# Reordering one engine's work at the end of a batch, and an output projection one group later

**Profiler page.** One profiled execution on the slowest core, in us unless ns is written; L12 is line 12 of the kernel. 1 busy time (PEld: TensorE's weight loads), 2 busy tenths in 40 slices (PEclk: granted clock), 3 DMA queues, 4 the chain that ended last, 5 costly groups with the idle time before them and its releaser, 6 DMA issues.

```text
span 2249.7 us, 37488 instructions
## 1 busy us (share of the span) xinstructions
PE 1908.2 (85%) x12790; PEld 1411.6 (63%) x12790; DVE 1331.0 (59%) x2515; ACT 782.1 (35%) x1411; POOL 805.3 (36%) x574
## 2 busy tenths in 40 slices
PE   5999999999999999999999998677976999950850
PEld 3777777777777777777777776435445666630740
DVE  5676766677677677677677676585146555560013
ACT  3445445445444444444444443021101222200210
POOL 3445445444454444553544543160010000026026
PEclk9999999999999999999999998888987999975875
DMA  6011111101011011011011001100020000032844
GB/s 232 20 41 38 38 40 40 47 30 58 29 38 50 29 48 40 29 48 40 29 48 40 29 11 42 45 1 1 0 94 1 1 1 1 1 106 74 255 149 105
DMA packets 51387, 110.54 MB, mean 49 GB/s; under 512 B 9463, under 2 KB 24412, under 8 KB 50702
## 3 DMA queue, kind: packets, MB, share of 16 engines
q1 hardware_dynamic: 42382, 95.38, 13.0%
q0 software_dynamic: 4608, 10.37, 1.8%
q10 hardware_dynamic: 4352, 4.20, 0.6%
HBM read 96.42 MB, written 15.73 MB: 50 GB/s over the span
## 4 chain that ended last, share of the span: by engine, by line
PE 68%; DVE 12%; issue 9%; POOL 5%; ACT 3%; DMA 2%; DVEq 0%; ACTq 0%; POOLq 0%; SPq 0%
PE psum L678 8%; PE psum L654 7%; PE psum L558 6%; PE psum L559 5%; PE psum L560 5%; PE psum L519 5%; PE psum L672 4%; PE psum L602 4%; PE psum L649 4%; PE psum L999 2%; DVE arena L1427 2%; PE psum L1063 2%; PE psum L865 2%; POOL gx_slots L2012 2%; DVE keys_parts L1466 2%
## 5 line engine op out<-in xcount | busy, mean ns | idle before, releaser
L1982 POOL TENSOR_TENSOR arena<-arena 128x1024 f32<-128x1024 f32 x144 | 348.1, 2417 | 167.9 <-ACT arena L1170 167.4
L1427 DVE TENSOR_REDUCE arena<-psum 128x1 f32<-128x512 f32 x400 | 270.1, 686 | 152.5 <-PE psum L602 146.4
L654 PE MATMUL psum<-q_hi,keys_parts 128*128 128x256 f32 (+1 forms) x832 | 291.7, 374 | 0.0
L1170 ACT ACTIVATE arena<-psum 128x512 f32<-128x512 f32 (+1 forms) x416 | 240.4, 595 | 127.4 <-PE psum L654 101.2
L1157 ACT ACTIVATE arena<-arena 128x256 f32<-128x256 f32 (+1 forms) x209 | 87.3, 418 | 523.9 <-DVE arena L1484 523.9
L678 PE MATMUL psum<-arena 128*128 128x256 f32 (+1 forms) x832 | 235.2, 405 | 0.0
L654 PE MATMUL psum<-q_lo,keys_parts 128*128 128x256 f32 (+1 forms) x832 | 213.6, 279 | 0.0
L602 PE MATMUL psum<-keys_parts,q_max 128*128 128x512 f32 (+1 forms) x528 | 198.3, 406 | 2.9 <-DVE arena L1427 2.6
L1971 POOL TENSOR_TENSOR arena<-arena 128x256 f32<-128x256 f32 (+1 forms) x176 | 129.2, 734 | 197.0 <-DVE arena L1489 194.8
L1466 DVE TENSOR_TENSOR keys_parts<-arena,keys_parts 64x512 fp32r<-64x512 f32 (+1 forms) x272 | 155.1, 570 | 67.7 <-ACT keys_parts L1120 63.7
L558 PE MATMUL psum<-w_hi,ctx_hi 128*128 128x512 f32 (+1 forms) x418 | 187.3, 448 | 3.0 <-ACT keys_parts L1120 3.0
(11 more groups left out here) (276 smaller groups left out, 3504.3 us busy)
## 6 DMA issues: line engine op xcount, KB each, us to landing
arena<-in_ctxT SPq DMA_DIRECT2D x48, 512.0 KB, 4.4
arena<-in_ctx SPq DMA_DIRECT2D x48, 512.0 KB, 3.6
arena<-in_w_gu SPq DMA_DIRECT2D x16, 768.0 KB, 8.4
arena<-in_w_dn SPq DMA_DIRECT2D x16, 384.0 KB, 7.1
gx_slots<-zeros SPq DMA_DIRECT2D x1, 4096.0 KB
arena<-gx_slots SPq DMA_DIRECT2D x16, 256.0 KB, 5.3
eo_slots<-arena ACTq DMA_DIRECT2D x16, 256.0 KB, 7.3
arena<-in_w_q SPq DMA_DIRECT2D x1, 2048.0 KB, 8.0
```

The costliest lines, as they stand in the source:

```text
L654: mm = nc.tensor.matmul(sbank[0:n, c, g * 4 * S:(g + 1) * 4 * S], keys_parts[:, 2 * c + g, t * P:t * P + n], part[:, 2 * c + g].rearrange( ...
L1170: nc.scalar.activation(PT[t % 2][0:n, c], sbank[0:n, c], ACT.Exp).then_inc(s["exp_done"], 1)
L1427: ins = nc.vector.tensor_reduce(maxq[:, u:u + 1, q], bank[:, 0:n], AX, ALU.max)
L1982: nc.gpsimd.tensor_tensor(accP[0:n], accP[0:n], PT[t % 2][0:n], ALU.add).then_inc(s["acc_done"], 1)
```

**Old kernel.**

| what | value |
|---|---|
| median of 3 runs | 2255.43 us (2248.79 to 2259.99) |
| profiled execution | 2251.41 us, span 2249.7 us |
| TensorE busy | 1908.2 us, 85% of the span |
| VectorE busy | 1331.0 us, 59% |
| ScalarE, GpSimd busy | 782.1 us (35%), 805.3 us (36%) |
| stretch 1000 to 1200 us, in the loop | TensorE 195.68, VectorE 139.25, ScalarE 97.24, GpSimd 94.33 us busy; granted clock 0.97 |
| stretch 1820 to 1880 us, layer-1 attention | TensorE 54.97, VectorE 30.62, ScalarE 15.00 us busy; granted clock 0.97 |
| one maximum over 512 scores (L1427) | 0.69 us |
| the two reads of the outputs (L1527, L1529) | 0.42 us each |
| output projection of a group (L999) | 64 matmuls in 13.98 us |

**Task.**

```python
# layer 0 cross attention (16 heads of 16), context: (16, 1601, 256)
Q = query @ Wq.T + bq;  K = key_value @ Wk.T + bk;  V = key_value @ Wv.T + bv
attn = softmax(Q K^T / sqrt(16));  x = x + (attn @ V) @ Wo.T + bo
# layer 1 cross attention, on the same context: k = feature_map(kv @ Wk.T)
kv_summary = einsum('bhsd,bhse->bhde', k, v);  k_sum = k.sum(-2)
# layer 1 self attention, 16 heads of 128, 4 groups of keys and values
sq = elu_plus_one(q);  sk = elu_plus_one(k)
kv = einsum('bhsd,bhde->...', sk, v);  qkv = sq @ kv;  norm = sq @ sk.sum(2)
x = x + (qkv / (norm + 1e-6)) @ Wo.T
```

**Modification.** In the loop: the context's fourth chunk is split by ScalarE ahead of the exponentials of tile 12, and by VectorE directly behind the third chunk; the last chunks' keys are subtracted half by half with the diagonal between the halves of chunk 2; the outputs are read out of PSUM behind the first values of the next batch; the maxima are regrouped over tiles 8 to 12 (2, 3, 3, 3, 1 units instead of 3, 3, 2, 2, 2). In layer 1, the output projection of a group runs between the denominators and the numerators of the next group.

```diff
                     [("next", 0, 2), ("next", 0, 3), ("next", 0, 4)],
-                    [("next", 0, 5), ("next", 0, 6), ("next", 0, 7)],
-                    ["denA", ("next", 1, 0), ("next", 1, 1)],
-                    [("next", 1, 2), ("next", 1, 3)],
-                    [("next", 1, 4), ("next", 1, 5)],
-                    [("next", 1, 6), ("next", 1, 7)]]
+                    [("next", 0, 5), ("next", 0, 6)],
+                    [("next", 0, 7), "denA", ("next", 1, 0)],
+                    [("next", 1, 1), ("next", 1, 2), ("next", 1, 3)],
+                    [("next", 1, 4), ("next", 1, 5), ("next", 1, 6)],
+                    [("next", 1, 7)]]
...
# TensorE, layer 1: outputs_of(kh) holds the old loop over "o" unchanged
+                if kh >= 1:
+                    outputs_of(kh - 1)
                 for j in range(B // 2):
                     n = f"n {kh} {j}"
...
                 spread(B // 2 - 1)
-                for j in range(NT // 2):
-                    n = f"o {kh} {j}"
...
+            outputs_of(KVH1 - 1)
...
# ScalarE, loop, tile t
+                    if t == CT - 1:
+                        act.wait_ge(s["vk_filled"], 1 + CT * b + t + 1)
+                        context_high(b + 1, CQ - 1)
                     for c in range(KC):
                         act.wait_ge(s["st_filled"], 1 + 2 * CT * b + 2 * t + c + 1)
...
-                    if t % 4 == 3 or t == CT - 1:
+                    if t % 4 == 3:
...
# VectorE, loop
-            def keys_low(b, q):
+            def keys_low(b, q, halves=(0, 1)):
...
-                for c in range(KC):
+                for c in halves:
...
+                context_low(b + 1, CQ - 1)
                 units(SLOTS_OF[CT - 1])
-                context_low(b + 1, CQ - 1)
                 minus_maximum(0, 8 * b + 8, number(b, ("next", 1, UNITS - 1)))
-                keys_low(b + 1, 2)
+                keys_low(b + 1, 2, (0,))
                 maxima_on_diagonal(b, "diagA", 0, 1 + 2 * CT * b + 2 * PHASE)
-
-                dve.wait_ge(s["pvg_done"], 1 + CT * (b + 1))
-                nc.vector.tensor_tensor(outputs, obank[:, 0:D], factorT, ALU.mult).then_inc(s["ostep"], 1)
-                dve.wait_ge(s["ostep"], 1 + 4 * b + 1)
-                nc.vector.tensor_tensor(outputs, obank[:, D:2 * D], outputs, ALU.add).then_inc(s["o_read"], 1)
+                keys_low(b + 1, 2, (1,))
                 keys_low(b + 1, 3)
...
                 take_values(b + 1, 0)
 
+                dve.wait_ge(s["pvg_done"], 1 + CT * (b + 1))
+                nc.vector.tensor_tensor(outputs, obank[:, 0:D], factorT, ALU.mult).then_inc(s["ostep"], 1)
+                dve.wait_ge(s["ostep"], 1 + 4 * b + 1)
+                nc.vector.tensor_tensor(outputs, obank[:, D:2 * D], outputs, ALU.add).then_inc(s["o_read"], 1)
...
# VectorE, layer 1
+                if kh >= 1:
+                    add_to_x(f"o {kh - 1}")
                 for j in range(B // 2):
                     n = f"n {kh} {j}"
...
-                add_to_x(f"o {kh}")
+            add_to_x(f"o {KVH1 - 1}")
```

More of the change, by code:

```diff
@@ L925, in _, with outputs_of @@
             landed("ln4", 1)
+            def outputs_of(kh):
+                for j in range(NT // 2):
+                    n = f"o {kh} {j}"
+                    bank = V.put(n)
+                    pe.wait_ge(V.emptied, V.room(n))
+                    pe.wait_ge(V.emptied, V.empty(f"n {kh} {2 * j + 1}"))
+                    for i in range(2):
+                        for h in range(G1):
+                            mm = nc.tensor.matmul(bank[:, i * D:(i + 1) * D], attnT[:, h, (2 * j + i) * P:(2 * j + i + 1) * P],
+                                                  w_o1[:, kh * G1 + h, :], start=(i == 0 and h == 0), stop=(h == G1 - 1), skip_group_check=True)
+                    mm.then_inc(V.filled, 1)
             for kh in range(KVH1):
```

**Outcome.** The kernel now needs 0.57% more time.

The changed kernel took 2269.49 us (median of 20 runs, 2259.52 to 2285.71), the kernel before 2255.89 us (median of 20 runs, 2248.31 to 2266.56): a ratio of 1.0057 with a 95% interval of 1.0038 to 1.0075. It is slower by 0.57%, and outside the predicted range. The profiled execution has a span of 2265.6 us, against 2249.7 us.

A forecast was written before the change was run, and what follows sets the result against it. TensorE was taken to bound both stages. Loop 0 to plus 8 us and layer 1 minus 10 us gave minus 2 to minus 10, likeliest minus 7: 2248 us, range 2236 to 2261.

The forecast's parts named there:

- The hold itself: Batch end: small context difference seems held 3.61 us by GpSimd's queries' low parts; behind the big one, probably still waits.
- The end of the batch: Next batch's values start some 0.5 us later if the small difference still waits; about as now if VectorE gets in first.
- The first wait: TensorE's wait for the diagonal before the denominators, 1.1 us a batch on average, should go; little reaches the end.
- The start of the next batch: Reading outputs behind the values adds two 0.42 us operations there, against about 0.4 us slack: some 0.4 us lost.
- The regrouping: One maximum (0.69 us) fewer ahead of tile 9 takes some 0.5 us, at most 0.7 us, off the longer features' wait.
- Layer 1: Three of four waits for the reciprocal's low part (13.8 us) filled with the previous group's output projection: minus 10 us.
- strongest way to slower: Tail and start both lose (0.95 us a batch, 15 us), regrouping gives nothing, full banks eat layer-1 gain: 2270 us.

**Why the prediction was wrong.**

The prediction was 2248 us, likeliest within half a per cent and rather faster; the change came out 0.57% slower (2269.49 us against 2255.89 us). The sum had two parts, a gain in layer 1 and a small loss in the loop. The first was right in kind; the second failed in one term, the end of the batch.

**Main cause.** At the end of every batch the next values start 12.27 us behind the weighted sums of tile 11 instead of 10.72 us, and these 1.55 us are the loop's loss of about 1.5 us a batch. They start when ScalarE's last key copy is done, and VectorE's chain ahead of this copy has become longer. The fourth chunk's small context difference is held until GpSimd ends the low parts of the next queries, in either order. The regrouping moved the end of this hold back by 0.75 us, as a third maximum now stands ahead of the last tile's values. The difference was put ahead of the last maximum, which so runs behind the hold. And the diagonal stands ahead of the last key copy. With the fourth chunk put back in its old place, the values started 11.55 us behind the sums, a batch took 83.21 us instead of 84.26 us (82.77 us before the change), and the kernel 0.9972 of the time of before instead of 1.0057. With the old grouping of the maxima as well, they started at 10.82 us: these two moves make 1.45 of the 1.55 us. With GpSimd's low parts made to wait for the difference, and nothing else undone, the hold was 2.48 us instead of 4.81 us and the values started at 11.58 us: it is the hold that makes the new place of the fourth chunk a loss.

**The hold itself: right.** The prediction said that the small difference seemed held until the queries' low parts end, and that right behind the big one it would meet the sum and probably still wait. It did: it ended at 1073.62 us, the low parts at 1073.46 us. The Trainium skill, "SBUF — State Buffer", section "Who interferes with whom", says that a VectorE instruction with two SBUF inputs contends with a GpSimd instruction that reads SBUF, and that the loser is blocked for the whole of the other. The trace agrees: the difference took 4.81 us with two GpSimd operations to wait for, and 2.48 us with one. It shows besides that the difference, pending since 1073.62 - 4.81 = 1068.81 us, did not get in ahead of the low parts, which began only at 1071.10 us.

**The end of the batch: mis-sized, the step that failed.** The prediction said that the values would start some 0.5 us later than now. They start 1.55 us later.
- The maximum behind the hold (0.68 us) and the diagonal (1.21 us) lengthen the chain, and about 1.4 us of this could be taken up, the distance between the last key copy and the values before. That gives 0.45 us by itself, near the 0.5 us forecast.
- The regrouping makes the big difference, GpSimd's sum and the low parts end about 0.75 us later in the batch, and so the hold. TensorE also waits 12.7 us in all for the big difference ahead of the next keys. The prediction saw the regrouping only as a gain. This is most of what it left out.
- The diagonal also costs 0.23 us for the wait of its own write, ahead of the second half of the keys. The three together make some 1.4 of the 1.55 us.

The clock adds nothing on average: the values took 4.35 us, against 4.36 us before, though single batches go from 2.90 to 5.29 us.

**The first wait moves rather than goes: right.** The prediction said that the wait for the diagonal should go and little of it reach the end. It fell from 16.7 us to 4.0 us, and 19.0 us for the last key copy came. With the diagonal put back behind both halves, the first wait was 24.1 us, the values started 12.18 us behind the sums and a batch took 84.43 us: the diagonal's place is not the cause.

**The start of the next batch: a loss of half the size.** Reading the outputs behind the values was priced at 0.4 us a batch. From the maximum behind the first values to the values of tile 3 there are 6.51 us in the batches before, 1152.86 - 1146.34 = 6.52 us in one of them. In the changed kernel this took as long in ten of 15 batches, as in 1091.72 - 1085.21 = 6.51 us. In the five whose values ran at full clock, in 2.90 us, it took 7.08 us or a little more, with a wait for VectorE's key features at its end:

```profile
1000.07 0.40 PE L602 MATMUL psum<-keys_parts,q_max 128*128 128x512 f32 x1
...
1007.15 0.50 PE L558 MATMUL psum<-w_hi,ctx_hi 128*128 128x512 f32 x1 [0.41 <-DVE arena L1498]
```

That is 0.21 us on average. With the fourth chunk and the grouping put back it was 0.39 us, as more batches started fast. The two reads stand in VectorE's way there, between the features of tiles 0 and 1; they were not undone by themselves.

**The regrouping: half right.** It was to take 0.5 us a batch off the wait for the key features. The tiles behind the start of the batch became 0.29 us shorter (60.88 us instead of 61.17 us), but the hold ended later for it. Put back by itself, the old grouping let the values start only 0.16 us sooner, as two maxima then stood behind the hold; with the fourth chunk in its old place, 0.73 us.

**Layer 1: right, a little low.** The prediction had minus 10 us for three of four waits filled with the output projection; the stage shrank by 13.1 us, and one wait of 3.1 us is left of 13.8 us. So the waits account for 10.7 us; where the other 2.4 us come from stays open. With this part alone, the kernel ran at 0.9917 of before.

So the loop lost 1.49 us a batch where 0 to 0.5 us was forecast, and layer 1 took back a little over half. The prediction's strongest way to slower ended at 2270 us, next to the measured time, but by luck: it had the layer-1 gain and the regrouping's gain lost, and both came, while the end of the batch lost three times what it had there.

**What to carry to other kernels.**

When an operation sits in the timeline for far longer than its size explains, find out what ends it before moving it up: if it is another engine's work, starting sooner only holds up what stands behind it, and work that doesn't meet the hold belongs ahead of it. When a wait is removed at the end of a chain, follow the same chain to the engine's next wait, as the chain's length decides and not the order of its last links. A filler moved out of a late tile has a cost where it lands: here it delayed the values that everything at the batch's end starts from. Two such moves can hide each other, so undo them together as well as one at a time.

**What the runs showed that I had not expected.**

A small VectorE difference that was ready during one GpSimd operation also waited for the next, which followed at once (4.81 us). It got in only when that second operation was itself made to wait (2.48 us).

A sum of waits that falls is not time gained: with the old grouping put back into the changed kernel, TensorE's waits in the loop fell by 11.4 us (45.8 to 34.4 us), but the values started only 0.16 us a batch sooner, as VectorE's chain sets their start. TensorE came to its waits later, at a mean granted clock of 0.80 instead of 0.85 between the sums of tile 11 and the values, which fits. With one execution of each kernel, whether the grouping has to do with the clock stays open.
